# Second layer of a mixture of experts on Trainium2: three fp32r passes instead of fp32 for half the tokens of seven experts

**Trace summary.** The page is one execution under the profiler, slowest core; times in us unless marked ns, Lnnn a source line. Parts: engine busy times, 40 slices in busy tenths (PEclk is TensorE's granted clock), DMA queues, the critical chain, the costliest instruction groups (busy, mean ns, idle before and its releaser), DMA issues.

```text
span 76.4 us, 1231 instructions; the slowest of 8 cores (75.2 to 76.4 us)
## 1 busy us (share of the span) xinstructions
PE 67.9 (89%) x392; PEld 48.9 (64%) x394; DVE 59.6 (78%) x229; ACT 42.7 (56%) x74; POOL 11.9 (16%) x25
## 2 busy tenths in 40 slices
PE   3997899998974999899999999999999999999600
PEld 1332664764410824498888877888889999999500
DVE  2457398999989599590999999953998998899960
ACT  6107789809499003689699999489995000030130
POOL 3039800000000074400560000000000000030150
PEclk9999999999999659999999999999999999999999
DMA  0779899980000000000000000000000000000202
GB/s 4 158 161 200 161 360 275 422 336 22 9 0 0 0 0 0 0 0 4 0 0 0 0 0 9 0 0 0 4 0 0 0 0 9 0 0 1 67 0 69
DMA packets 2278, 4.34 MB, mean 57 GB/s; under 512 B 216, under 2 KB 1504, under 8 KB 2144
## 3 DMA queue, kind: packets, MB, share of 16 engines
q1 hardware_dynamic: 2272, 4.26, 19.2%
HBM read 4.00 MB, written 0.26 MB: 56 GB/s over the span
## 4 chain that ended last, share of the span: by engine, by line
PE 61%; DVE 19%; ACT 5%; DMA 5%; issue 3%; POOL 2%; POOLq 1%; SPq 1%; ACTq 0%
PE bank L980 18%; PE bank L956 10%; PE bank L957 10%; PE bank L961 10%; DMA X<-in_x 5%; PE bank L848 4%; PE bank L905 3%; PE bank L915 2%; ACT L404 2%; PE bank L1030 1%; DVE q L608 1%; PE bank L868 1%; DVE q L610 1%; POOL rs L329 1%; PE bank L1014 1%
## 5 line engine op out<-in xcount | busy, mean ns | idle before, releaser
L848 PE MATMUL bank<-idle 128*128 128x512 bf16 x46 | 13.2, 430 | 1.7 <-DVE idle L523 1.2
L980 PEld LDWEIGHTS bank<-w_s,hid 128*128 128x128 f32 x128 | 14.4, 192 | 0.1
L980 PE MATMUL bank<-w_s,hid 128*128 128x128 f32 x128 | 14.5, 275 | 0.0
L956 PE MATMUL bank<-tT_hi,w_hi 128*128 128x512 f32 (+1 forms) x34 | 13.2, 392 | 0.2 <-ACT tT_hi L441 0.2
L957 PE MATMUL bank<-tT_hi,w_lo 128*128 128x512 f32 (+1 forms) x34 | 12.9, 381 | 0.0
L961 PE MATMUL bank<-tT_lo,w_hi 128*128 128x512 f32 (+1 forms) x34 | 12.6, 381 | 0.0
L458 ACT ACTIVATE glu<-bank,b1g 128x512 f32<-128x512 f32 x16 | 10.9, 689 | 2.3 <-PE bank L961 2.2
L452 ACT ACTIVATE lin<-bank,b1l 128x512 f32<-128x512 f32 x16 | 10.9, 689 | 0.1
L848 PEld LDWEIGHTS bank<-idle 128*128 128x128 bf16 x48 | 4.8, 109 | 9.7 <-issue 3.4
L770 DVE SCALAR_TENSOR_TENSOR acc<-bank,wts,acc 128x128 f32<-128x128 f32 x32 | 9.9, 345 | 1.1
L755 DVE SCALAR_TENSOR_TENSOR hid<-glu,lin 128x1024 f32<-128x1024 f32 (+1 forms) x9 | 9.9, 1105 | 0.8
(11 more groups left out here) (137 smaller groups left out, 87.9 us busy)
## 6 DMA issues: line engine op xcount, KB each, us to landing
w_s<-in_w SPq DMA_DIRECT2D x4, 512.0 KB, 9.4
w_s<-in_w SPq DMA_DIRECT2D x1, 1024.0 KB, 12.1
third_s<-in_third SPq DMA_DIRECT2D x1, 348.0 KB, 5.2
X<-in_x SPq DMA_DIRECT2D x2, 128.0 KB, 2.9
second_s<-in_second SPq DMA_DIRECT2D x1, 128.0 KB, 4.3
out<-fin SPq DMA_DIRECT2D x1, 128.0 KB, 1.9
out<-fin SPq DMA_DIRECT2D x2, 64.0 KB, 1.6
first_s<-in_first SPq DMA_DIRECT2D x1, 99.0 KB, 3.7
```

The lines of the kernel that those rows point to most:

```text
L848: pe.matmul(bank[:, to, :], idle[:, 0:P], idle[:], start=True, stop=True)
L956: pe.matmul(dst, w1_hi[:, e, c], tT_hi[:, t], start=True, stop=False)
L980: return pe.matmul(to, hid[:, e, h, j * P:(j + 1) * P], w2_s[:, e, h * D:(h + 1) * D], start=(h == 0), stop=(h == HB - 1))
```

**Old kernel.**

- time, median of 3 (lowest to highest): 78.55 us (78.49 to 78.80)
- the profiled execution: 78.21 us; span 76.4 us, the slowest of 8 cores (75.2 to 76.4)
- granted TensorE clock, mean of each core: 0.966 to 1.0
- TensorE matmul busy: 67.9 us, 89%
- TensorE weight load busy: 48.9 us, 64%
- VectorE busy: 59.6 us, 78%
- ScalarE busy: 42.7 us, 56%
- GpSimd busy: 11.9 us, 16%
- chain that ended last, by engine: TensorE 61%, VectorE 19%, ScalarE 5%, DMA 5%

**Computes.**

```python
def _swiglu(h):
    x_glu = jnp.minimum(h[..., ::2], 7.0)
    x_lin = jnp.clip(h[..., 1::2], -7.0, 7.0)
    return x_glu * jax.nn.sigmoid(1.702 * x_glu) * (x_lin + 1.0)

# t: 512 x 128 per core; w: 512 x 8, two entries per token not zero
def body(acc, ew):
    w1, b1, w2, b2, we = ew          # w1 128 x 512, w2 256 x 128
    h = _swiglu(t @ w1 + b1)         # 512 x 256
    y = h @ w2 + b2
    return (acc + we[:, None] * y, None)
...
x = x + _layernorm(_L0_attn_ref(_layernorm(x), ...))
x = x + _layernorm(_L0_ffn_ref(_layernorm(x), ...))
```

**Modification.**

`hid` is now the same storage as `lin`. In the second phase (tiles 2 and 3), experts 0 to 6 multiply with three fp32r passes per half of the hidden features in place of one fp32 matmul. For this ScalarE rounds `w2` (four instructions of two experts each, before the first layer) and, after the first layer, `hid` of tiles 2 and 3 for one expert after the other; VectorE computes the low part of `w2` between the experts 3 to 6 of the first layer; GpSimd computes the low part of `hid`. High and low parts of `hid` are put in the storage of `w1_hi` and `w1_lo`. Tiles 0 and 1, and expert 7, stay in fp32.

```diff
-        hid = sb("hid", [P, NE, HB, T])
+        hid = lin
+        hid_hi = w1_hi[:].rearrange("p e (h t) -> p e h t", h=HB)
+        hid_lo = w1_lo[:].rearrange("p e (h t) -> p e h t", h=HB)
+        w2_hi = sb("w2_hi", [P, NE, HB * D], F32R)
+        w2_lo = sb("w2_lo", [P, NE, HB * D], F32R)
...
+        ROUNDED = NE - 1
+        LATE = slice(PT * P, T)
...
@@ GpSimd, after rstd_first(2), ahead of the last layer norm
+            for e in range(ROUNDED):
+                pool.wait_ge(hid_round, e + 1)
+                pool.tensor_tensor(hid_lo[:, e, :, :], hid[:, e, :, LATE], hid_hi[:, e, :, :].bitcast(F32),
+                                   ALU.subtract).then_inc(hid_rest, 1)
...
@@ ScalarE, before the last low part of w1
             act.activation(warm[:], two[:], ACT.Silu)
+            act.wait_ge(w2_in, 16)
+            for e in range(0, NE, 2):
+                act.activation(w2_hi[:, e:e + 2, :], w2_s[:, e:e + 2, :], ACT.Identity).then_inc(w2_round, 1)
...
@@ ScalarE, after the first layer
+            for e in range(ROUNDED):
+                act.wait_ge(hid_done, e + 1)
+                act.activation(hid_hi[:, e, :, :], hid[:, e, :, LATE], ACT.Identity).then_inc(hid_round, 1)
...
@@ VectorE
+            def w2_left(e):
+                dve.wait_ge(w2_round, e // 2 + 1)
+                dve.tensor_tensor(w2_lo[:, e:e + 2, :], w2_s[:, e:e + 2, :], w2_hi[:, e:e + 2, :].bitcast(F32),
+                                  ALU.subtract).then_inc(w2_rest, 1)
...
             for e in range(3, NE - 1):
                 gate_hidden(e, clip(e))
+                w2_left(2 * (e - 3))
...
@@ TensorE
+            def second_split(e, j, h, to):
+                d = slice(h * D, (h + 1) * D)
+                tokens = slice((j - PT) * P, (j - PT + 1) * P)
+                high, low = hid_hi[:, e, h, tokens], hid_lo[:, e, h, tokens]
+                pe.matmul(to, high, w2_hi[:, e, d], start=(h == 0), stop=False)
+                pe.matmul(to, high, w2_lo[:, e, d], start=False, stop=False)
+                return pe.matmul(to, low, w2_hi[:, e, d], start=False, stop=(h == HB - 1))
...
-                for h in range(HB):
-                    last = second_layer(e, j, h, y2_tile(n))
+                if j in pair(0) or e >= ROUNDED:
+                    for h in range(HB):
+                        last = second_layer(e, j, h, y2_tile(n))
+                else:
+                    pe.wait_ge(w2_rest, e // 2 + 1)
+                    pe.wait_ge(hid_rest, e + 1)
+                    for h in range(HB):
+                        last = second_split(e, j, h, y2_tile(n))
```

More of the change, by code:

```diff
@@ L233, in build @@
         hid_done = sem("hid_done")
+        w2_round = sem("w2_round")
+        w2_rest = sem("w2_rest")
+        hid_round = sem("hid_round")
+        hid_rest = sem("hid_rest")
         acc_done = sem("acc_done")
```

**Estimate beforehand.** TensorE, running the second layer without a gap, was taken as the bound: 3.4 us for passes plus 0.4 for its lead, 3.8, less some 0.3 hidden by overlap, gave +3.5 and 82.0 us, range 79.3 to 83.8.

**Outcome.** New time over old: 1.1076, so slower.

| | before | after |
|---|---|---|
| time, median of 5 | 78.55 us (78.49 to 78.80) | 86.53 us (86.46 to 88.04) |
| ratio, after to before | | 1.1076, 95% interval 1.0969 to 1.1183 |
| spans of the 8 cores, profiled execution | 75.2 to 76.4 us | 82.5 to 84.7 us |

The account below looks back on a forecast made before the run.

Parts of the forecast that it names:

- The step that failed: GpSimd's low part of hid: up to 2 us an expert, mostly hidden by TensorE's slower pace, so nothing added.
- The second failed step: Second layer, ahead of tile 8: VectorE's later sums cost TensorE's eight-tile lead about 0.4 us.
- The passes: Second layer, 14 tiles: weight load of 128 columns, about 110 ns, outlasts a pass; six take 0.66 us a tile.
- The term of 3.4 us: TensorE, second layer: six passes at 0.11 us cost 0.24 us more a tile, over 14 tiles.
- the delay: VectorE before its first sum: four w2 subtractions at 0.68 us add 1.0 us, moving sums from 59.93 to about 61.
- 0.4 at most for a faster TensorE: Faster-ending case: TensorE saves 1.4 us, nearly never idle VectorE lets through 0.4 at most: 78.1 us; chance of faster 0.04.

**Why the prediction had the direction and missed the size.**

The prediction said 82.0 us (79.3 to 83.8); 86.53 was measured. The terms, as the runs give them (medians of the spans of cores 0 to 3, as differences from the kernel before on the same chip, 75.8 us on one and 76.0 us on the other):

| what | us | from |
|---|---|---|
| six fp32r passes at the step of four fp32 instructions | +2.85 | the passes without any subtraction |
| VectorE's four subtractions of w2 | +0.5 | these, with fp32 matmuls and without GpSimd's subtractions |
| both, with GpSimd's subtractions begun after the last product | +3.5 | the changed kernel with one wait more |
| GpSimd's subtractions beside VectorE's last clips and products | +3.05 | the changed kernel with TensorE's gap filled with idle matmuls, 82.55 - 76.0 = 6.55; less 3.5 |
| clock at half behind TensorE's gap | +1.5 | the changed kernel, 84.0, less 82.55 |

The third row holds the first two; it and the last two make 8.05 us. All of the splitting with fp32 matmuls cost 5.3 us, and with the 2.85 of the passes this makes 8.15. The last row compares two sessions; by the slowest core it is 86.53 - 84.93 = 1.6 us.

**The main cause.** The largest part that the forecast lacked is a collision of GpSimd with VectorE, 3.05 us by itself and 1.5 more through the clock. ScalarE rounds the first `hid` at about 58 us, and GpSimd begins at once to subtract, while VectorE still has the last clips and products ahead of it. The two products took 3.42 us in place of 1.28, the two clips 1.84 in place of 0.75, 3.2 us together. VectorE's first sum came 6.6 us after the start of the second layer (63.59 against 57.03) in place of 2.5; the other 0.9 us are VectorE's own subtractions. TensorE, with a lead of eight tiles, stood for 3.3 us. Making GpSimd wait for the last product took the clips and products to 0.75 and 1.28 us and left a kernel only 3.5 us slower than before. With ScalarE rounding and GpSimd idle they took 0.76 and 1.29 us, so it was GpSimd.

**The mechanism of it.** Three kinds of VectorE instruction were held up, all of them from SBUF alone: the clips, the products, and even operations on 128x2 elements (1.01 and 1.32 us in place of 0.17 and 0.16). Its sums, with one operand in PSUM, took 0.29 us each with GpSimd at work. To read SBUF alone is not enough to be held up: the layer norm's statistics, on one SBUF input, took 0.47 and 0.30 us beside GpSimd, as before. The Trainium skill, "SBUF — State Buffer", section "Who interferes with whom", says that a VectorE instruction with two SBUF inputs contends with a GpSimd instruction that reads SBUF, as do the two-port performance modes, that the later one waits for the whole of the other, and that one with at most one SBUF input outside those modes does not contend. By that rule the products wait and the sums and statistics don't; the trace agrees, with 3.42, 0.29 and 0.47 us. The clips have one input. They ran at twice the products' pace in the kernel before (0.42 us for 512 elements and 0.69 for 1024, against 0.68 and 1.22), which fits a two-port mode, but no run here shows that this is why they were held up.

**The step that failed.** The prediction said of GpSimd that an expert might cost 2 us and that TensorE's slower pace would mostly hide that, and so put it into the sum at nothing. As a question of throughput this held: seven subtractions took 9.97 us, 1.42 each, and TensorE never waited for one. What wasn't asked is whom GpSimd holds up while it runs: 3.05 us. The second failed step follows from it: TensorE's wait at the end of its lead of eight tiles was put at about 0.4 us, and was 3.3 us.

**The clock was left out.** The prediction has no term for it. After TensorE's gap of 3.3 us the granted clock was 0.50 (1.2 GHz) on five of the eight cores of the profiled execution, until 67 to 69 us; 32 instructions took 5.44 us on such a core and 3.81 on one that kept its clock. The five ended at 84.1 to 84.7 us, the other three at 82.5 to 83.5, and the metric is the slowest core. With the gap filled by idle matmuls the clock stayed at 1.00 on all cores in this stage and the kernel took 84.93 us in place of 86.53.

**The passes: right mechanism, a term a little too large.** The prediction said that the weight load of 128 columns, 0.11 us by an estimate from loads of 8 and 128 columns, sets the step of an fp32r pass, so that six passes cost more than the four instructions of fp32. The step was 0.11 us, and with 32 stationary columns it was 0.06 with the same moving columns. (Fewer stationary columns also make a narrower result, and no run separates the two.) The Trainium skill, "TensorE: Matmul & The Clock Gate", section "LDWEIGHTS (loading the stationary operand)", gives a load as its columns divided by 1.2, in ns, which makes 107 for 128 columns (an estimate from that page); the trace agrees within 5 ns, with steps of 111. The term of 3.4 us came out as 2.85. The forecast divided 13.41 us by 32 tiles, but that stretch of the chain of waits holds 120 instructions, 30 tiles; a tile lasted 0.45 us before, not 0.42, which takes 0.3 us off the term.

**VectorE: the delay right, its price too high.** Four subtractions of 0.68 us moved the first sum by 0.9 us (1.0 was said), yet only 0.5 us reached the end. The prediction took 0.34 us a sum for VectorE's own speed, and VectorE for nearly never idle. It is a mean of two paces of the kernel before: from 59.93 us, with tiles waiting, sums started every 0.26 us, and from 64.37 us at the pace of TensorE's tiles, every 0.45 us. The kernel with 32 stationary columns and no subtractions ended 1.15 us earlier than the kernel before (77.36 against 78.51). The prediction allowed 0.4 at most for a faster TensorE.

Not settled: why some cores kept their clock through the same gap of 3.3 us and others did not, and 0.25 us between 3.1 us by the steps of the passes and the 2.85 measured. The direction came out as said, but less than half of the loss has the cause that the prediction named.

**What to carry to other kernels.**

Count a matmul of few moving columns by its step in the trace, not by its passes: with 128 stationary and 128 moving columns, each of the two instructions of an fp32 matmul and each fp32r pass stepped at 0.11 us, so trading four of one for six of the other costs time. Before giving GpSimd elementwise work, list what VectorE does in the same stretch, how many inputs it reads and from where; a GpSimd chain beside VectorE's clips and products on the critical path cost 3 us here, and 1.5 through the clock, and one wait took both back. A gap in TensorE's work can have a second price, the clock behind it, and with eight cores the time is that of one that pays it.

**What the runs showed of the hardware that was not expected.**

- A VectorE instruction on 128x2 elements in SBUF took 1.32 us beside GpSimd's subtractions and 0.16 without them; sums with a PSUM operand took 0.29 us beside them, and two batch-norm statistics of 128x128 from SBUF 0.47 us with them and without.
- GpSimd pays too: seven subtractions of 128x512 took 9.97 us where they met the products, and 8.67 us (1.24 each) where they began after the products and met mostly sums.
- Cores of one execution differ: after the same gap of 3.3 us core 3 kept the full clock, and core 4 fell to half. Their spans are 82.5 and 84.7 us.
- VectorE's sums of 128x128 from PSUM start every 0.26 us (10 in 2.66 us on core 4, the last one's 0.35 us among them) when nothing is waited for, though each is recorded with 0.34 to 0.35 us. The mean duration of a row of the profile is not its step.
